# Graph attention layer on one core: another order of VectorE's softmax steps in the third stage

**Profile.** How to read it: one execution, slowest core, us unless ns; L and a number is a source line. 1 busy time by engine, 2 the same in 40 slices (tenths; PEclk the granted TensorE clock), 3 DMA queues, 4 the chain that set the end, 5 groups by cost and what they waited for, 6 DMA issues and landing times. The chain is left out here.

```text
span 3773.0 us, 127757 instructions
## 1 busy us (share of the span) xinstructions
PE 2337.1 (62%) x49027; PEld 2006.6 (53%) x49027; DVE 2711.7 (72%) x4077; ACT 1790.2 (47%) x5251; POOL 2284.6 (61%) x2218
## 2 busy tenths in 40 slices
PE   8986011366665666666666666666666676666668
PEld 7943011365555555555555555555555565555546
DVE  8899988576766676677676677667677676777713
ACT  0024000555555565555555555555555555565512
POOL 0000000677777777777777777777777777777723
PEclk9998555677877787877777778778778877888765
DMA  1053000688888888888888888888888888843332
GB/s 35 0 199 118 0 0 13 163 228 226 227 220 220 221 226 218 223 220 226 219 225 219 226 222 222 222 227 227 221 223 227 226 226 218 227 88 59 59 89 78
DMA packets 369650, 653.79 MB, mean 173 GB/s; under 512 B 156138, under 2 KB 220441, under 8 KB 369068
## 3 DMA queue, kind: packets, MB, share of 16 engines
q0 software_dynamic: 167168, 445.45, 44.3%
q1 hardware_dynamic: 195212, 193.76, 18.7%
q10 hardware_dynamic: 6816, 7.38, 0.6%
HBM read 550.48 MB, written 64.85 MB: 163 GB/s over the span
## 5 line engine op out<-in xcount | busy, mean ns | idle before, releaser
L792 POOL DMA_INDIRECT kv<-kv_tab,slot_idx x1912 | 1972.4, 1032 | 607.9 <-issue 553.8
L885 PE MATMUL po<-ad,kv 128*32 128x128 f32 x30592 | 1304.7, 349 | 791.4 <-DMA ad<-at 790.4
L885 PEld LDWEIGHTS po<-ad,kv 128*32 128x32 f32 x30592 | 1237.7, 145 | 896.7 <-issue 891.9
L828 ACT ACTIVATE ex<-sx 32x128 f32<-32x128 f32 x3824 | 1175.1, 307 | 1000.6 <-DVE sx L1004 875.0
L940 DVE STREAM_TRANSPOSE kt<-kv 128x1024 f32<-128x1024 f32 x478 | 589.2, 1233 | 93.4 <-PE ps L869 52.1
L869 PE MATMUL ps<-kt,qd 128*32 128x64 f32 x15296 | 442.0, 231 | 247.8 <-issue 157.9
L784 POOL DMA_INDIRECT qg<-q_tab,blk_src x239 | 252.0, 1054 | 558.4 <-DMA blk_src<-head_src 485.9
L951 DVE STREAM_TRANSPOSE mt<-po 128x256 f32<-128x256 f32 x239 | 106.5, 446 | 590.2 <-PE po L885 557.5
L869 PEld LDWEIGHTS ps<-kt,qd 128*32 128x32 f32 x15296 | 336.5, 114 | 345.1 <-issue 326.7
L813 ACT ACTIVATE qd<-qt 32x256 f32<-32x256 f32 x956 | 395.8, 414 | 108.1 <-DVE qt L933 67.1
L972 DVE TENSOR_REDUCE den<-ex 128x64 f32<-128x512 f32 x239 | 250.4, 1048 | 157.6 <-ACT ex L828 125.5
(11 more groups left out here) (175 smaller groups left out, 1560.8 us busy)
## 6 DMA issues: line engine op xcount, KB each, us to landing
ad<-at SPq DMA_DIRECT2D x1912, 64.0 KB
sums<-summed SPq DMA_DIRECT2D x239, 136.0 KB
kv<-kv_tab,slot_idx POOLq DMA_INDIRECT x1912
kv_tab<-qkv SPq DMA_DIRECT2D x49, 256.0 KB, 2.0
sums<-zero ACTq DMA_DIRECT2D x1, 6936.0 KB, 21.8
q_tab<-qkv SPq DMA_DIRECT2D x49, 128.0 KB, 1.7
qg<-q_tab,blk_src POOLq DMA_INDIRECT x239
firsts<-summed SPq DMA_DIRECT2D x239, 1.1 KB
```

The source lines that it names most:

```text
L792: gp.indirect_dma_start(out=kv[:, r, j, :], out_offset=None, in_=kv_tab, in_offset=bass.IndirectOffsetOnAxis(ap=slot_idx[:, k, j:j + 1].bi ...
L828: last = act.activation(ex[32 * q:32 * q + 32, k % 2, :, :, :].rearrange("p (f i) g h -> p i f g h", i=BT)[:, x], sx[32 * x:32 * x + 32, k ...
L885: last = pe.matmul(po[32 * x:32 * x + 32, k % 2, P * half:P * half + P], kv[:, k % RING, j, HD + g * DH:HD + (g + 1) * DH], ad[:, k % 2, : ...
```

**Starting point.**

| what | before |
|---|---|
| median time | 3772.03 us (3768.39 to 3793.76, 3 runs) |
| profiled execution: its time, its span | 3774.78 us, 3773.0 us |
| mean granted TensorE clock | 0.768 of full speed |
| VectorE busy | 2711.7 us (72%) |
| TensorE matmul busy | 2337.1 us (62%) |
| GpSimd busy | 2284.6 us (61%) |
| ScalarE busy | 1790.2 us (47%) |
| gathers kv, queue's share of the 16 DMA engines (q0) | 44.3% |
| VectorE, a weight product (at), mean of 478 | 683 ns |
| VectorE, reciprocal of den, mean of 239 | 508 ns |
| spreading and other stores and loads (q1) | 18.7% |

**Computes.**

```python
Q = (x @ Wq.T + bq).reshape(-1, 8, 32)      # K, V likewise; 6250 nodes
scores = einsum('ehd,egd->ehg', Q[src], K[tgt]) * scale
attn = softmax(scores, axis=-1)
msg = einsum('ehg,egd->ehd', attn, V[tgt]).reshape(-1, 256) + edge_emb[edge_types]
messages = segment_sum(msg @ Wo.T + bo, src, 6250)
out = layernorm(x + messages)
```

**Change tried.** In VectorE's body of the third stage the operations stay the same and their order changes. From the sum over ex (den) on, the order before was: first turn of keys (s+1), reciprocal (s-1), transpose of scores (s), mask (s-1), maximum (s), two weight products (s-1), subtraction (s), second turn of keys (s+1). After it is: transpose of scores (s), reciprocal (s-1), maximum (s), mask (s-1), subtraction (s), two weight products (s-1), both turns of keys (s+1).

```diff
--- before.py
+++ after.py
@@ -971,11 +971,6 @@
                         dve.wait_ge(exped, s)
                         summed_up = tick(dve.tensor_reduce(den[:, :, :], ex[:, was, :, :, :].rearrange("p j g h -> p j h g"),
                                                            AX.X, ALU.add))
-                    if new:
-                        turn_k(*ahead, s + 1, 0)
-                    if old:
-                        dve.wait_ge(DCH, summed_up)
-                        inverted = tick(dve.reciprocal(den[:, :, :], den[:, :, :]))
                     if now:
                         dve.wait_ge(scored, 2 * s + 2)
                         if late(s, 2):
@@ -983,13 +978,21 @@
                         dve.transpose(sx[:, par, :, :].rearrange("p g c -> p (g c)"),
                                       ps[:, par, :, :, :].rearrange("p f g r -> p (f g r)")).then_inc(s_turned, 1)
                     if old:
+                        dve.wait_ge(DCH, summed_up)
+                        inverted = tick(dve.reciprocal(den[:, :, :], den[:, :, :]))
+                    if now:
+                        dve.wait_ge(s_turned, s + 1)
+                        most = tick(dve.tensor_reduce(mx[:, :, :], sx[:, par, :, :].rearrange("p (f g) c -> p f c g", f=2),
+                                                      AX.X, ALU.max))
+                    if old:
                         dve.wait_ge(DCH, inverted)
                         masked = tick(dve.tensor_tensor(rm[:, :, :, :], den[:, :, :].unsqueeze(1).to_broadcast([P, 2, TPS, H]),
                                                         valid[:, (k - 1) % UNROLL, :, :].unsqueeze(3).to_broadcast([P, 2, TPS, H]), ALU.mult))
                     if now:
-                        dve.wait_ge(s_turned, s + 1)
-                        most = tick(dve.tensor_reduce(mx[:, :, :], sx[:, par, :, :].rearrange("p (f g) c -> p f c g", f=2),
-                                                      AX.X, ALU.max))
+                        dve.wait_ge(DCH, most)
+                        dve.tensor_tensor(sx[:, par, :, :].rearrange("p (f g) c -> p f g c", f=2),
+                                          sx[:, par, :, :].rearrange("p (f g) c -> p f g c", f=2),
+                                          mx[:, :, :].unsqueeze(2).to_broadcast([P, 2, H, 4 * H]), ALU.subtract).then_inc(shifted, 1)
                     if old:
                         dve.wait_ge(DCH, masked)
                         if late(s, 2):
@@ -999,13 +1002,9 @@
                             last = dve.tensor_tensor(at[:, odd, :, :, :], ex[:, was, :, :, :],
                                                      rm[:, odd, :, :].unsqueeze(2).to_broadcast([P, TPS, H, H]), ALU.mult)
                         last.then_inc(weighed, 1)
-                    if now:
-                        dve.wait_ge(DCH, most)
-                        dve.tensor_tensor(sx[:, par, :, :].rearrange("p (f g) c -> p f g c", f=2),
-                                          sx[:, par, :, :].rearrange("p (f g) c -> p f g c", f=2),
-                                          mx[:, :, :].unsqueeze(2).to_broadcast([P, 2, H, 4 * H]), ALU.subtract).then_inc(shifted, 1)
                     if new:
-                        turn_k(*ahead, s + 1, 1)
+                        for half in range(2):
+                            turn_k(*ahead, s + 1, half)
                     if k == UNROLL - 1 and chain[0]:
                         dve.wait_ge(DCH, chain[0])
                         dve.sem_clear(DCH)
```

**Effect.** Run time went down by 0.5%.

The changed kernel takes 3758.76 us (median of 14 runs, 3750.63 to 3769.33) beside 3778.86 us for the kernel before (14 runs, 3764.41 to 3793.76). The ratio is 0.995 with a 95% interval of 0.9936 to 0.9965: half a per cent faster, about 19 us. One execution of each kernel was profiled: a span of 3757.9 us (before: 3773.0 us) at a granted TensorE clock of 0.765 (before: 0.768).

A forecast was written before the change was run, and what follows sets the result against it. The prediction took GpSimd's gathers, 2545 of 2600 us, to bound the third stage, alone once the consumers sped up. Two thirds of its 57 us of ring-buffer waits, 37 us, came off, giving 3735 us, range 3705 to 3785.

The forecast's parts named there:

- the size of what GpSimd could give back: Third stage, GpSimd's idle time waiting for TensorE to free ring buffers: 52 + 5 us, so hardly more than some 60 us returns.
- The fraction itself: Share of GpSimd's 57 us of ring-buffer waits in the third stage taken as gain: two thirds, 37 us.
- GpSimd bounds alone afterwards: Third stage: the consumers' gains exceed their lag of 0.25 us a super, so GpSimd alone sets the time.
- the consumers' lag: Third stage: the consumers lag behind GpSimd by 0.25 us a super, which earlier weights and exponentials would more than remove.
- the weights come earlier: VectorE ahead of the weights loses 1.23 us, gains 0.68 us: weights about 0.55 us earlier, 0.28 us a super.
- The wait for the exponentials: VectorE's sum over ex: subtraction 2.6 us earlier, exponentials start sooner, most of 83 us waited (0.4 us a super) goes.
- The way to the other side: VectorE's transpose of scores, 1.7 us earlier, waits on a slow TensorE clock: 36 us cost, 3808 us; slower by over 1% 0.10.

**Why the prediction was right in direction and wrong in size.**

**The main cause.** The stage has two bounds of nearly the same height, and the change lowers one. One bound is GpSimd, which issues nine gathers a super, each about 1.0 us with a gap of 0.3 us; that stream sets the end in the changed kernel, where only 7.5 us of its idle time are real waits for a free buffer in the ring of gathered keys and values. The other is the consumers, the engines and DMAs that work on the gathered data, and VectorE's new order makes them faster by far more than shows: with one of the eight gathers of keys and values left out, the old order took 3737.0 us and the new one 3658.0 us, 79 us apart, while with all gathers the new order won about 19 us (ratio 0.995). In the kernel before the consumers alone were good for 3737 us, and GpSimd without its 21 us of real waits for 3773 - 21 = 3752 us; with both bounds uneven, one then the other held the kernel up, and the two together gave 3773 us (that last step is argued, not shown). The kernel with seven gathers also moves an eighth less of keys and values, so the 3737 us may flatter the consumers a little; the difference of 79 us has the same traffic on both sides. As long as the gathers last as long, a gain on VectorE alone can pass those 21 us only by what it wins in the other gaps and behind the last gather. The kernel with only the first turn of keys moved to the end took 3741.2 us, 30 us less than the kernel before beside it, and its profile shows where they are: 15 us in GpSimd's gaps, 11 us in the length of the gathers, 4 us behind the last one.

**The step that failed: the size of what GpSimd could give back.** The prediction took all of GpSimd's idle time that the profile puts down to TensorE, 52 + 5 us of 2600 us, as waiting for ring buffers, and two thirds of it, 37 us, as gain. Most of it was no wait. The gap between two gathers is 0.30 us even when nothing is waited for, and in the whole stage 115 of 129 gaps under TensorE's name, 60 us in all, were just that gap. The real waits, what exceeds 0.30 us a gap, were 21 us, and they fell to 7.5 us, a gain of 13.5 us by this term. What the fraction was taken of was nearly three times too large. The fraction itself, two thirds, had no working behind it; that it came near (13.5 / 21 = 0.64) is luck. Dividing the total by the count, 54.1 / 109 = 0.50 us beside 0.31 us for the gaps with no wait, would have shown it before the run. (Two thirds of 57 us are 38 us, not 37; nothing hangs on that.)

**Left out: the gathers' own length.** The sum held GpSimd's gathers fixed. They aren't. The timeline of the kernel before, where a gather meets VectorE's products and subtraction (start us, us, what):

```profile
1190.13 1.00 POOL L792 DMA_INDIRECT kv<-kv_tab,slot_idx  x1 [0.30 <-issue]
...
1191.17 1.28 DVE L999 TENSOR_TENSOR at<-ex,rm 128x512 f32<-128x512 f32 x2
1191.44 2.49 POOL L784 DMA_INDIRECT qg<-q_tab,blk_src  x1 [0.31 <-issue]
...
1192.37 0.68 DVE L1004 TENSOR_TENSOR sx<-sx,mx 128x512 f32<-128x512 f32 x1
...
1192.97 1.24 DVE L940 STREAM_TRANSPOSE kt<-kv 128x1024 f32<-128x1024 f32 x1
...
1194.24 1.00 POOL L792 DMA_INDIRECT kv<-kv_tab,slot_idx  x1 [0.30 <-issue]
```

The gather at 1191.44 lasts 2.49 us instead of 1.00 us. It starts 0.27 us after the first weight product, lies beside the products and the subtraction until 1193.05, and ends 0.88 us later, beside the transpose of keys. Over the stage of that kernel the 529 gathers that overlap a weight product or the subtraction exceed 1.00 us by 75 us in sum, though only 203 of them last over 1.10 us; the 1622 others exceed it by nothing (-2 us). The Trainium skill, "GPSIMD Engine Reference", section 1 Specifications, says that GpSimd shares its SBUF interfaces with VectorE, with contention for instructions of VectorE that have two SBUF inputs; by that rule the products and the subtraction disturb, and the transposes don't, and the trace agrees (75 us of excess against -2 us). The mask, 0.25 us long, has two SBUF inputs as well, and there the trace shows no disturbance: the 196 gathers that met it and none of those three exceed 1.00 us by 1 us in sum. The changed kernel had 80 us of such excess, the kernel with only the first turn of keys moved to the end had 65 us. The change therefore got nothing back here: all its gathers together took 2232.3 us, 8 us more than before (2224.4 us), those of the other kernel 2213.1 us, 11 us less. One step of the order was moved by itself: with only the subtraction put back behind the weight products the excess was 54 us and all gathers took 2206.1 us, 26 us less than in the changed kernel. So the order bears on how the two engines fall together; that is one profiled execution of each kernel, and how much of it would come back in another is not shown.

**Right: GpSimd bounds alone afterwards.** The prediction said that the consumers' lag would go and GpSimd alone would set the time. VectorE's turns of keys, which before waited 29.8 us in all for gathered data, waited 144.1 us after, 44 us of it between 800 and 3400 us and the rest at the two ends of the stage: the consumers have caught up with the gathers. Before and after, over the whole span:

```profile
DVE kt L940 <- DMA kv<-kv_tab,slot_idx: 29.8, 27, 5.5
```

```profile
DVE kt L940 <- DMA kv<-kv_tab,slot_idx: 144.1, 43, 5.5
```

**Right in direction: the weights come earlier.** Arithmetic from the order gave 0.55 us earlier weights, and half of that, 0.28 us, for each super, as the consumers' loop runs over two. From the trace (supers 20 to 214), the distance from the transpose of po to the end of the weights fell from 7.80 to 7.59 us only. With seven gathers, where GpSimd doesn't hold the consumers, it fell from 8.06 to 7.60 us, and the period of a super from 12.10 to 11.82 us, beside the 0.28 us that was forecast for the earlier weights. That match is luck at least in part. By the same arithmetic the turn alone moved brings the weights 1.23 us earlier, 0.62 us a super; with seven gathers the period fell only to 11.79 us, by 0.31 us. The wait for the exponentials went as forecast, 83.1 to 2.8 us between 800 and 3400 us. In exchange the products now wait for the DMAs to have read the previous weights, 16.1 to 129.4 us.

**What the experiments add: the parts pull against each other.** With the first turn of keys alone moved behind the rest the kernel took 3741.2 us, ratio 0.9917 (0.9901 to 0.9933) to the kernel before. With the softmax steps alone reordered it took 3788.9 us, ratio 1.004 (1.0027 to 1.0053). So the whole gain comes from the turn, 1.23 us that no longer stand ahead of the weights, and the subtraction ahead of the weights, with the scores transposed earlier, gives 0.33 to 0.4% back, though it starts the exponentials sooner. The prediction counted both as gains, the second through 83 us of saved waits. How that loss divides between the subtraction and the earlier transpose stays open: with the subtraction put back alone the kernel took 3749.9 us, ratio 0.9932 (0.9917 to 0.9948), between the 0.9917 without the interleaving and the 0.995 of the whole change.

**The way to the other side**, that VectorE would ask for the scores too early on a slow TensorE clock and wait, was seen rightly as a mechanism: its wait for scores ahead of their transpose grew from 25.2 to 142.6 us between 800 and 3400 us, and its waits for scores in all from 77.3 us, with the 52.1 us that the turns of keys waited before, to the same 142.6 us. But it isn't a matter of a slow clock all along. In the changed kernel 20 waits of 5.3 to 7.9 us make up 127 of the 142.6 us. They come one every 122 us or so, which is ten bodies, and TensorE's program turns its loop every ten bodies. VectorE there:

```profile
2025.36 1.07 DVE L972 TENSOR_REDUCE den<-ex 128x64 f32<-128x512 f32 x1
2032.52 0.72 DVE L978 STREAM_TRANSPOSE sx<-ps 128x512 f32<-128x512 f32 x1 [6.09 <-PE ps L869]
2033.16 0.51 DVE L982 RECIPROCAL den<-den 128x64 f32<-128x64 f32 x1
```

and TensorE in the same stretch:

```profile
2028.21 1.50 PE L869 MATMUL ps<-kt,qd 128*32 128x64 f32 x44 [5.60 <-issue]
2031.53 0.85 PE L869 MATMUL ps<-kt,qd 128*32 128x64 f32 x20 [1.83 <-issue]
2032.32 1.23 PE L899 MATMUL pb<-mt,member 128*128 128x259 f32 x2
```

TensorE stands still 5.60 us, released by nothing that the profile shows, and in the middle of the scores once more 1.83 us. VectorE waits 6.09 us for them. The kernel before has such stops at the same distance, 5.81 us at 940.4 us for one; its order spent part of them on the turn of keys and the reciprocal. The change as a whole still came out faster, since the consumers had gained more than this.

**What to carry to other kernels.**

When one engine issues without a pause, what a change elsewhere can win is that engine's real wait, as long as its own instructions last as long; take the plain gap between its instructions off every wait under another's name before you call the rest a ceiling. To see what a new order is worth behind such a bound, take a slice of the bounding work away in both orders and compare those two, and time each half of a reordering by itself: here one half was worth 0.8% and the other cost 0.4%. Put the operation that frees a long chain of DMA and matmul ahead of work that only the next round needs.

**What the runs showed of the hardware.**

A gather issued by GpSimd took 2.49 us instead of 1.00 us when it met two weight products and a subtraction of VectorE in a row, each of which reads two tiles of SBUF (0.68 us each), and about 1.00 us beside transposes and reductions, 1.13 us at most. Most gathers that met such an instruction weren't held: 203 of 529 in the kernel before took over 1.10 us. In the kernel before 14 gathers of 2151 lasted over 1.7 us; in the kernel after one did.

VectorE's reduction over the maximum took 1026 ns before and 912 ns after, and the transpose of the scores 657 and 699 ns, with the same shapes. It went by what stands ahead of them in all eight kernels: the maximum took 1006 to 1042 ns behind the mask and 912 to 926 ns behind the reciprocal, and the transpose 656 to 661 ns behind the reciprocal, 699 to 701 ns behind the sum over ex and 676 ns behind the turn of keys. Why stays open.
